# Order of the output fold and the next unit's first scores in a distance-decayed attention kernel

### What does this kernel compute?

```python
scores = einsum('bhqd,bhkd->bhqk', q, k) / sqrt(dk)
p_ = softmax(where(mask, scores, -1e32), axis=-1) * mask
distcum = cumsum(p_, axis=-1)
disttotal = p_.sum(-1, keepdims=True)
dist = sqrt(clip((disttotal - distcum) * pos, 0.0))
total_effect = clip(exp(dist * gamma), 1e-05, 100000.0)
p = softmax(where(mask, scores * total_effect, -1e32), axis=-1)
p = p.at[:, :, 0, :].set(0.0)
out = einsum('bhqk,bhkd->bhqd', p, v)
```

### What does the change do?

TensorE issues the first scores of the step's unit ahead of the fold, and VectorE issues the copy of the rows behind the step's maximum. No instruction is added or removed, and each keeps its waits.

```diff
@@ pe_step
                 elif before and last(before) and u == 0:
                     for k in range(NT - TILES_BEHIND, NT):
                         pe_values(pe, before, k)
+                front, v = at(i, c, s, 0)
+                if front:
+                    pe_front(pe, front, v)
                 m, u = at(i, c, s, ROWS)
                 if m and u % 4 == 3:
                     following, v = at(i, c, s, SUM)
                     pe_rows(pe, m, u // 4, tiles_of(v)[-1] if v > u else NT + tiles_of(v)[-1] if following else NT)
-                front, v = at(i, c, s, 0)
-                if front:
-                    pe_front(pe, front, v)
@@ dve_step
                     dve.wait_ge(sem("products"), m.n * NT + tiles_of(u)[-1] + 1)
                     dve.tensor_copy(ot[u // 4 % 2][:], op[:]).then_inc(sem("ot"), 1)
+                m, u = at(i, c, s, MAX)
+                if m:
+                    dve.wait_ge(sem("scores1"), m.n * NU + u + 1)
+                    dve.tensor_reduce(negmax[:, m.p, u:u + 1], s1[u % 2][:, 0:WIDTH[u]], AX.X, ALU.max,
+                                      negate=True).then_inc(sem("negmax"), 1)
                 m, u = at(i, c, s, KEEP)
                 if m and u % 4 == 3:
...
                     done = tp[rows_bank(q)][:, 0:4 * G * VW].rearrange("p (n a w) -> p a n w", n=2, a=2)
                     dve.tensor_copy(o[:, :, q:NB - q:NB - 1 - 2 * q, :], done).then_inc(sem("o"), 1)
-                m, u = at(i, c, s, MAX)
-                if m:
-                    dve.wait_ge(sem("scores1"), m.n * NU + u + 1)
-                    dve.tensor_reduce(negmax[:, m.p, u:u + 1], s1[u % 2][:, 0:WIDTH[u]], AX.X, ALU.max,
-                                      negate=True).then_inc(sem("negmax"), 1)
```

### Where does the old version spend its time?

The page is one execution under the profiler, slowest core; times in us unless marked ns, Lnnn a source line. Parts: engine busy times, 40 slices in busy tenths (PEclk is TensorE's granted clock), DMA queues, the critical chain, the costliest instruction groups (busy, mean ns, idle before and its releaser), DMA issues. The chain is left out here.

```text
span 3899.9 us, 86528 instructions
## 1 busy us (share of the span) xinstructions
PE 3391.3 (87%) x31424; PEld 1781.6 (46%) x31424; DVE 3428.7 (88%) x5924; ACT 3158.1 (81%) x4919; POOL 2677.5 (69%) x2616
## 2 busy tenths in 40 slices
PE   6888838899989888888898888898989888897898
PEld 2333314445544444445454445454445445444443
DVE  4766659999999999999999999999999999996676
ACT  1222229999999999999999999999999999997344
POOL 0001128888888888888888888888888888886000
PEclk9999969999999999999999999999999999999899
DMA  3222210000000000000000000000000000000111
GB/s 103 59 57 61 57 49 11 18 18 19 17 17 17 17 17 17 17 17 17 17 17 19 18 19 17 17 17 17 17 17 17 17 17 18 19 19 8 48 47 37
DMA packets 222269, 101.67 MB, mean 26 GB/s; under 512 B 174528, under 2 KB 191296, under 8 KB 221376
## 3 DMA queue, kind: packets, MB, share of 16 engines
q1 hardware_dynamic: 221888, 96.67, 10.3%
HBM read 66.22 MB, written 30.41 MB: 25 GB/s over the span
## 5 line engine op out<-in xcount | busy, mean ns | idle before, releaser
L774 POOL TENSOR_TENSOR xe<-xe,far 128x1024 f32<-128x1024 f32 (+15 forms) x1024 | 1323.3, 1292 | 323.2 <-DVE xe L751 304.6
L751 DVE TENSOR_TENSOR_SCAN xe<-s,zero 128x1024 f32<-128x1024 f32 (+15 forms) x1024 | 1311.6, 1281 | 4.9 <-ACT s L711 1.5
L599 PE MATMUL s<-ks,qs 96*64 96x512 bf16 (+7 forms) x6144 | 850.2, 338 | 344.6 <-DVE xe L751 137.4
L742 DVE TENSOR_REDUCE negmax<-s 128x1 f32<-128x1024 f32 (+15 forms) x1024 | 736.8, 720 | 111.2 <-PE s L601 106.9
L711 ACT ACTIVATE s<-s,negmax 128x1024 f32<-128x1024 f32 (+15 forms) x1024 | 770.0, 752 | 78.7 <-DVE negmax L742 73.2
L695 ACT ACTIVATE pt<-tp 128x512 f32<-128x512 f32 (+3 forms) x1536 | 774.8, 562 | 61.5 <-PE tp L653 60.8
L765 POOL TENSOR_SCALAR xe<-xe,max 128x1024 f32<-128x1024 f32 (+15 forms) x1024 | 740.7, 723 | 73.8 <-DVE max L723 73.6
L653 PE MATMUL tp<-ident,xe 128*128 128x128 f32 x4608 | 786.1, 281 | 0.0
L706 ACT ACTIVATE xe<-xe,rtot 128x1025 f32<-128x1025 f32 (+15 forms) x1024 | 753.0, 832 | 0.0
L723 DVE CUSTOM_DVE_ANT_0 xe<-xe,s 128x1024 f32<-128x1024 f32 (+15 forms) x1024 | 726.3, 709 | 19.2 <-issue 4.0
L653 PEld LDWEIGHTS tp<-ident,xe 128*128 128x128 f32 x4608 | 614.5, 145 | 105.4 <-issue 14.3
(11 more groups left out here) (140 smaller groups left out, 2492.0 us busy)
## 6 DMA issues: line engine op xcount, KB each, us to landing
qs<-qk_parts SPq DMA_DIRECT2D x384, 48.0 KB
ks<-qk_parts SPq DMA_DIRECT2D x384, 48.0 KB
qk_parts<-part SPq DMA_DIRECT2D x96, 128.0 KB, 2.3
xT<-in_xT SPq DMA_DIRECT2D x32, 256.0 KB, 3.7
value_rows<-va SPq DMA_DIRECT2D x64, 72.0 KB, 1.6
vals<-value_rows SPq DMA_DIRECT2D x64, 72.0 KB, 1.8
attended_rows<-o SPq DMA_DIRECT2D x128, 36.0 KB
os<-attended_rows SPq DMA_DIRECT2D x32, 144.0 KB, 3.0
```

The costliest lines, as they stand in the source:

```text
L599: pe.matmul(dst[g * R:(g + 1) * R, lo:hi], qs[m.p][g][:, q:q + R], ks[m.p][g][:, lo:hi], start=True, stop=hi < w)
L742: dve.tensor_reduce(negmax[:, m.p, u:u + 1], s1[u % 2][:, 0:WIDTH[u]], AX.X, ALU.max, negate=True).then_inc(sem("negmax"), 1)
L751: dve.tensor_tensor_scan(behind(m, u)[:, ::-1], s1[u % 2][:, 0:WIDTH[u]][:, ::-1], zero[:, 0:1].to_broadcast([P, WIDTH[u]]), 0.0, ALU.add, ...
L774: pool.tensor_tensor(span(m, u), span(m, u), far[:, m.s, T - WIDTH[u]:T], ALU.mult).then_inc(sem("far"), 1)
```

### What were the times without the change?

| what | value |
|---|---|
| time before, median of 3 runs | 3902.36 us (3895.22 to 3903.73) |
| the profiled execution, its own time | 3901.86 us |
| its span | 3899.9 us |
| TensorE matmul (PE) busy | 3391.3 us, 87% |
| VectorE (DVE) busy | 3428.7 us, 88% |
| ScalarE (ACT) busy | 3158.1 us, 81% |
| GpSimd (POOL) busy | 2677.5 us, 69% |
| from 600 to 3500 us: PE, DVE, ACT, POOL busy | 2598.7, 2776.0, 2800.6, 2506.5 us of 2900 |

### Did it help?

New time over old: 1.0585, so slower.

The changed kernel takes 4127.32 us (median of 6, 4120.12 to 4137.15) against 3898.76 us before (median of 6): a ratio of 1.0585, 95% interval 1.0571 to 1.0598. That is 228 us slower, above the forecast range.

The account below looks back on a forecast made before the run. The prediction took VectorE to set the attention stage's pace. It added 109 us of copy waits and 32 us of lateness to 3902 us, giving 4043, and took a little off for unseen slack: 4035 us, range 3980 to 4110.

Parts of the forecast that it names:

- the direction: Whole kernel: slower by over 0.2%, chance 0.90; within 0.2%, chance 0.04.
- 109 us forecast: Attention stage, VectorE's copy of the rows waiting for the exposed fold: 1.7 us a pair, 109 us over 64 pairs.
- lateness: TensorE's second scores and transposes move 0.6 to 0.9 us later, so VectorE's maximum waits: 0.5 us a pair, 32 us.
- a way to a faster kernel: Transposes after the fold stay at full speed, saving 83 us; copy waits +55; about 3874 us; chance of faster 0.06.
- the longer idle stretch: TensorE's idling ahead of the first scores, said to speak against the clock staying at full speed; no size given.

### Why was the prediction wrong?

**What set the time.** VectorE paces the attention stage: what it waits and works more in the changed kernel's trace (98.5, 96.6 and 20.8 us) is nearly the whole growth of the span, 219.6 us. The change's loss of 228 us (3898.76 to 4127.32 us, ratio 1.0585) comes from TensorE's half, the fold behind the first scores, and has two parts of like size. About 109 us are the order itself: the fold, once done in idle time, stands between the first scores and the second, and VectorE's copy of the rows waits for it. About 119 us are TensorE's clock: it runs at half speed in more stretches, just ahead of scores that VectorE then waits for. The numbers: filling TensorE's idle time with four matmuls, whose results nothing reads, in steps 1 and 13 of the new order took its ratio from 1.0585 to 1.0127; two such matmuls in step 1 of the old order took that from 1 to 0.9848. The difference of the two filled kernels is 2.8% of the old time, the rest, 3.1%, the clock. The spans of the filled kernels' traces, 3978.3 and 3853.5 us, put the order at 125 us and the clock at the other 95 of the span's 219.6. The fillers left 48 us (new order) and 34 us (old order) of half speed and may cost time themselves, so the split is approximate.

**Right: the direction and its mechanism.** The forecast had the fold as hidden before and exposed after, with VectorE's copy waiting about 0.5 us for it in step 2 and 0.3 to 0.45 us in steps 6, 10 and 14. One pair of the changed kernel's trace has 0.55, 0.34, 0.12 and 0.37 us (0.68, 0.36, 0.14 and 0.43 on average over all pairs): step 10 is below the forecast, step 2 above. Such waits grew by 98.5 us in all, against 109 us forecast. With one fold matmul in place of four, which leaves out the rows of three units in four, these waits went from 102.6 to 2.1 us. TensorE's half of the change alone took 4169.5 us (ratio 1.0645); VectorE's half alone, the copy behind the maximum, took 1.0087 times the old time: the loss is TensorE's.

**Right in kind, too large: lateness.** That the later second scores and transposes make VectorE's maximum wait a little was put at 32 us. With the fillers in both orders, and so mostly at full clock, the maximum's waits are 80.5 us in the new and 61.3 in the old: 19 us.

**Wrong: the clock was held at what it was.** The sum priced TensorE's later work at the speed it had before. The clock came up only as a way to a faster kernel, in which folding behind the scores would keep the speed up; the longer idle stretch was named as speaking against that, but was given no price. It went the other way: half speed covers 416 us of the attention stage in place of 174 us. Where it had come once a pair, ahead of the 960-wide maximum (50 of 64 pairs), it now comes there in 61 and ahead of the 576-wide one in 26, where it had been 3. A pair that meets it there waits 2.24 us on average, one that doesn't 0.50 us. The waits of the maximum grew by 96.6 us (111.2 to 207.8) where 32 were forecast. The forecast looked at one pair, in which a stretch at half speed cost the 960-wide maximum 1.48 us, but it wasn't asked whether a second such stretch could appear.

**Also missed: overlap.** Before, the copy overlapped its neighbour by some 0.1 us; a copy that has waited for the fold doesn't. VectorE's busy time in the record grew by 20.8 us though it does the same work. With the fillers in both orders it is 19.6 us, so it belongs to the order's part. That this part, 109 us by the ratios, equals the 109 us forecast for the copy's waits alone is chance: the waits were fewer, and the lost overlap and the lateness come on top.

**What stays open.** What exactly makes the clock fall. Filling the idle time ahead of the first scores removes most of it (26 pairs to one, the stage's first, ahead of the 576-wide maximum), be it by ending the gap or by the work put in. More idle time there is not enough: with the fold cut to one matmul in the old order, TensorE idled 1.21 us ahead of step 1's first scores in place of 0.49, and half speed covered 174 us, as before, with a ratio of 0.9937. In the new order, idle time is followed by scores, fold, second scores and transposes without a gap (from 2109.67 us to about 2116.5 in the changed kernel's trace), and with the fold shorter the fall ahead of the 576-wide maximum came in 13 pairs in place of 26. That fits a fall that needs both.

Another reading fits as well. Step 1's idle time and its fold, taken together, are 1.56 us (0.49 and 1.07) in the old order and 1.65 us (1.21 and 0.44) with the fold cut there, both with 174 us of half speed. In the new order they are 1.97 us (1.52 and 0.45) with the fold cut, with 256 us, and 2.63 us (1.43 and 1.20) as it stands, with 416 us. So shortening the fold in the old order may have left half speed alone because idle time only took the fold's place. The fillers put work of another kind into the gap and don't compare here. No run separates the two readings.

### What carries over to other kernels?

When an engine idles before a wait, work that stands there is free, and the same work behind the wait is paid; before moving it, look at which gap it fills now. If the engine is TensorE, look also at the granted clock in every step that follows a gap, over many repetitions and not one, and try a few unneeded matmuls in the gap: here they made the old kernel 1.5% faster. Price a move once with the clock as it is and once with each stretch behind a new gap at half speed.

### What did the runs show of the hardware?

- Half speed followed gaps of TensorE of only 0.4 to 1.4 us. In the old order the gaps in step 1 and 2 were 0.44 and 0.40 us, and the clock was at 0.57 from 2024 to 2028 us; the pairs without such a stretch had no wait at the 960-wide maximum. The length of the gap did not decide: a gap of 0.90 us ahead of the scores at 2016.58 us of the same trace was followed by the full clock (1.00 from 2018 to 2024 us).
- Added work made the kernel faster: 128 more matmuls of 128x512 in bf16, two for each pair, took the old order from 3913.57 to 3855.1 us; 512 of them, with the change in place, took the ratio from 1.0585 to 1.0127, and half speed from 416 to 48 us of the attention stage.
- Folds 0.6 us shorter (273.0 to 113.1 us of TensorE's busy time over 256 folds), in the old order, left half speed at 174 us of the attention stage and the maximum's waits at 111.3 us.
